# Two token mixtures of experts computed with the inner units on the partitions, W1 streamed tile by tile, and two reordered steps in attention

## The edit

The first product of a token tile swaps its sides. Four chunks of W1, 128 by 128, are the stationary side and the turned tokens move, so the result has the inner units on the partitions. The first bias then is one value per partition and goes into ScalarE's activation (Silu or Gelu straight from PSUM) or, for the gate of m = 0, into one VectorE instruction per chunk. The four turns of the result and their copy are gone, as are the bias adds on VectorE and the spread copies of the biases. W1 no longer lies in SBUF: SyncE reads each tile's expert number and streams its matrices (two for m = 0, one for m = 1, 256 KB each) into a ring of three slots. The W2 of m = 1 is loaded after the last stream of m = 0 has been issued, and no longer within the first attention. The loops of the token mixtures are one iteration shorter, since one stage less is in flight. In each attention step the third group of heads is attended to before the maxima are turned, ScalarE finishes its last exponentials before it copies the maxima, and VectorE adds the step's output before its last two reductions.

```diff
-        wa0, wb0, w20 = views([([E, F], F32), ([E, F], F32), ([E, FC, D], F32)])
-        b1row0, = views([([2, E, F], F32)], wide)
-        wa1, w21 = views([([E, F], F32), ([E, FC, D], F32)], wide)
-        b1row1, = views([([E, F], F32)], side)
-
-        tile_bufs = [([XG, D], F32), ([2, P], F32), ([2, F], F32), ([2, F], F32), ([2, F], F32), ([2, FC, P], F32),
-                     ([YT, D], F32)]
+        w20, w1ring0 = views([([E, FC, D], F32), ([WS, 2, F], F32)])
...
-                done = w_ld[e // 2]
-                if m == 0:
-                    sp.dma_start(wa0[:, e, :], W1a[e]).then_inc(done, 16)
-                    sp.dma_start(wb0[:, e, :], W1b[e]).then_inc(done, 16)
-                    sp.dma_start(w20[:, e], W2[e].rearrange("(c p) d -> p c d", p=P)).then_inc(done, 16)
-                else:
-                    sp.dma_start(wa1[:, e, :], e_w1[0][e]).then_inc(done, 16)
-                    sp.dma_start(w21[:, e], e_w2[0][e].rearrange("(c p) d -> p c d", p=P)).then_inc(done, 16)
+                w2, src = ((w20, W2), (w21, e_w2[0]))[m]
+                sp.dma_start(w2[:, e], src[e].rearrange("(c p) d -> p c d", p=P)).then_inc(w_ld[e // 2], 16)
+
+            def tile_weights(m):
+                ring, sources = ((w1ring0, (W1a, W1b)), (w1ring1, (e_w1[0],)))[m]
+                sp.wait_ge(prep[m].eid, m + 1)
+                for n in range(NTILE):
+                    e = sp.value_load(eid[0:1, n:n + 1], min_val=0, max_val=E - 1)
+                    if n >= WS:
+                        sp.wait_ge(moe[m].a_mm if m else moe[m].b_mm, m * NTILE + n - WS + 1)
+                    for i, src in enumerate(sources):
+                        sp.dma_start(ring[:, n % WS, i, :], src[bass.ds(e, 1)].rearrange("a p f -> (a p) f")
+                                     ).then_inc(w1_ld[n % WS], 16)
 
             def bias_rows(m):
-                if m == 0:
-                    sp.wait_ge(g.b1, 1)
-                    sp.dma_start(b1_dram, weT[0:3 * E * FC, :]).then_inc(g.b1_st, 16)
-                    sp.wait_ge(g.b1_st, 16)
-                n = 2 if m == 0 else 1
-                row0 = b1row0.rearrange("p n e f -> p (n e f)") if m == 0 else b1row1.rearrange("p e f -> p (e f)")
-                src = b1_dram[2 * E * FC * m:2 * E * FC * m + n * E * FC, :].rearrange("(a r) p -> a (r p)", a=1)
-                sp.dma_start(row0, src.to_broadcast([P, n * E * F])).then_inc(moe[m].row, 16)
...
-                    if l == 0:
-                        for e in ((0, 1), (2, 3), (4, 5), (6, 7), (), ())[b]:
-                            expert_weights(1, e)
-                        if b == 4:
-                            bias_rows(1)
+                    if l == 0 and b == 4:
+                        bias_rows(1)
...
             store_rows(0)
+            tile_weights(0)
+            for e in range(E):
+                expert_weights(1, e)
             combine_loads(0)
             attention(0)
             store_rows(1)
+            tile_weights(1)
...
                 def nonlinear(n):
-                    act.wait_ge(x.ab, m * NTILE + n + 1)
-                    if m == 0:
-                        act.activation(a32[:, n % 2, :], a32[:, n % 2, :], ACT.Silu).then_inc(x.act, 1)
-                    else:
-                        if n >= 2:
-                            act.wait_ge(x.t_mm, m * NTILE + n - 1)
-                        act.activation(u[:, n % 2, :], a32[:, n % 2, :], ACT.Gelu).then_inc(x.u, 1)
-
-                def u_out(n):
-                    act.wait_ge(x.t_mm, m * NTILE + n + 1)
+                    e = act.value_load(eid[0:1, n:n + 1], min_val=0, max_val=E - 1)
+                    bias = experts_col("e_b1" if m else "b1a")
+                    act.wait_ge(x.a_mm, m * NTILE + n + 1)
                     if n >= 2:
                         act.wait_ge(x.y_mm, m * NTILE + n - 1)
-                    act.activation(uT[:, n % 2].rearrange("p c t -> p (c t)"), bank[4 + n % 2][:], ACT.Copy
-                                   ).then_inc(x.uT, 1)
-
+                    for c in range(FC):
+                        chunk = bank[n % 2][:, c * P:(c + 1) * P]
+                        if m == 0:
+                            act.activation(a32[:, n % 2, c, :], chunk, ACT.Silu, bias=bias[:, bass.ds(e, 1), c]
+                                           ).then_inc(x.act, 1)
+                        else:
+                            act.activation(u[:, n % 2, c, :], chunk, ACT.Gelu, bias=bias[:, bass.ds(e, 1), c]
+                                           ).then_inc(x.u, 1)
+
+                act.wait_ge(prep[m].eid, m + 1)
                 x_out(0)
                 x_out(1)
                 nonlinear(0)
-                for n in range(NTILE + 1):
-                    if n >= 1:
-                        u_out(n - 1)
-                    if n + 2 < NTILE:
-                        x_out(n + 2)
+                for n in range(1, NTILE):
                     if n + 1 < NTILE:
-                        nonlinear(n + 1)
+                        x_out(n + 1)
+                    nonlinear(n)
...
                 def step(b, k, more_a, more_b):
                     if more_a:
                         part(b + 2, (k + 2) % RING, 0)
-                    if b:
-                        attended(b - 1, 1)
-                    if more_a:
                         part(b + 2, (k + 2) % RING, 1)
                     exps(b, 0)
                     exps(b, 1)
                     exps(b, 2)
                     normal_T(b + 1)
                     attended(b, 0)
-                    exps(b, 3, [0])
+                    exps(b, 3)
                     maxima_T(b + 1)
-                    exps(b, 3, [1, 2])
+                    attended(b, 1)
...
+                def gate(n, e):
+                    bias = experts_col("b1b")
+                    dve.wait_ge(x.b_mm, n + 1)
                     if n >= 2:
-                        dve.wait_ge(x.t_mm, m * NTILE + n - 1)
-                    dve.tensor_tensor(u[:, n % 2, :], a32[:, n % 2, :], b32[:, n % 2, :], ALU.mult).then_inc(x.u, 1)
-
-                def y_out(n):
+                        dve.wait_ge(x.y_mm, n - 1)
+                    for c in range(FC):
+                        dve.wait_ge(x.act, FC * n + c + 1)
+                        dve.scalar_tensor_tensor(out=u[:, n % 2, c, :], in0=bank[2 + n % 2][:, c * P:(c + 1) * P],
+                                                 scalar=bias[:, bass.ds(e, 1), c], in1=a32[:, n % 2, c, :],
+                                                 op0=ALU.add, op1=ALU.mult).then_inc(x.u, 1)
+
+                def y_out(n, e):
                     dve.wait_ge(x.y_mm, m * NTILE + n + 1)
                     if n >= YT:
                         dve.wait_ge(sct[n % YT], m * SCT[n % YT] + 16 * (n // YT))
-                    b2e = b2row[:, bass.ds(expert.pop(n), 1), :].rearrange("p a d -> p (a d)")
-                    dve.tensor_tensor(yt[:, n % YT, :], bank[7 if m == 0 else (7, 3)[n % 2]][:, 0:P], b2e, ALU.add
+                    b2e = b2row[:, bass.ds(e, 1), :].rearrange("p a d -> p (a d)")
+                    dve.tensor_tensor(yt[:, n % YT, :], bank[(7, 3 if m else 5)[n % 2]][:, 0:P], b2e, ALU.add
                                       ).then_inc(x.ye, 1)
 
                 dve.wait_ge(prep[m].eid, m + 1)
-                dve.wait_ge(x.row, 16 * (m + 1))
                 dve.wait_ge(x.b2row, 16 * (m + 1))
-                biased(0)
-                for n in range(NTILE + 2):
+                before = None
+                for n in range(NTILE + 1):
+                    e = dve.value_load(eid[0:1, n:n + 1], min_val=0, max_val=E - 1) if n < NTILE else None
                     if m == 0 and n < NTILE:
-                        gate(n)
-                    if n >= 2:
-                        y_out(n - 2)
-                    if n + 1 < NTILE:
-                        biased(n + 1)
+                        gate(n, e)
+                    if n:
+                        y_out(n - 1, before)
...
                     normalize(b + 1)
                     if more_b:
-                        for u in range(6, SUNITS):
+                        for u in range(6, 10):
                             reduce(b + 1, u)
+                    residual(b + 1)
+                    if more_b:
+                        reduce(b + 1, 10)
+                        reduce(b + 1, 11)
                         minus_max(b + 1)
-                    residual(b + 1)
...
                 def first(n):
-                    expert[n] = pe.value_load(eid[0:1, n:n + 1], min_val=0, max_val=E - 1)
+                    pe.wait_ge(w1_ld[n % WS], 2 * m * W1_LD[n % WS] + 16 * (2 - m) * (n // WS + 1))
+                    pe.wait_ge(x.xT, m * NTILE + n + 1)
+                    for i in range(2 - m):
+                        if n >= 2:
+                            read = (x.u if m else x.act, x.u)[i]
+                            pe.wait_ge(read, FC * (m * NTILE + n - 1))
```

(143 more changed lines are left out.)

9 lines of the change are left out of this document (removed).

## What the kernel has to compute

```python
# first layer: LoRA-adapted linear, then a gated mixture of experts, top 2 of 8
h  = x @ W_base.T + b_base + 2.0 * lora(x, As, Bs, cond)
xn = rmsnorm(h) * ln_w
we = top2_softmax(xn @ Wg + bg)                       # 8 experts, K = 2
x  = x + sum_e we[e] * ((silu(xn @ W1a[e] + b1a[e]) * (xn @ W1b[e] + b1b[e])) @ W2[e] + b2[e])
# second layer: a masked, conditioned linear, then two blocks
z = x @ mixed_weight(cond) + bias
for l in range(2):
    z = z + causal_attention(layernorm(z))            # 16 heads of 8 features
    h = layernorm(z)
    moe = token_moe if l == 0 else seq_moe            # gelu experts, 128 -> 512 -> 128, top 2 of 8
    z = z + moe(h)
return x + z
```

## The kernel as it stood

| stage, us from the span's start | us | PE busy | DVE busy | ACT busy | POOL busy | granted clock | DMA GB/s |
|---|---|---|---|---|---|---|---|
| start, routing of m = 0 (0 to 56.7) | 56.7 | 23.92 | 38.11 | 8.53 | 13.84 | 0.69 | 268 |
| tiles of m = 0 (to 188) | 131.3 | 128.41 | 104.56 | 58.69 | 71.39 | 0.98 | 38 |
| combining, norms (to 232) | 44.0 | 22.45 | 32.88 | 10.62 | 11.06 | 0.69 | 89 |
| attention 0 (to 377) | 145.0 | 119.36 | 99.59 | 75.00 | 49.82 | 0.96 | 109 |
| routing of m = 1 (to 405) | 28.0 | 7.94 | 16.99 | 1.61 | 3.75 | 0.50 | 17 |
| tiles of m = 1 (to 517) | 112.0 | 100.95 | 38.26 | 59.00 | 72.69 | 0.97 | 45 |
| combining, norms (to 557) | 40.0 | 15.76 | 26.95 | 10.53 | 12.72 | 0.59 | 104 |
| attention 1 (to 689) | 132.0 | 114.14 | 95.47 | 74.37 | 46.67 | 1.00 | 60 |
| sequence experts (to 765) | 76.0 | 64.79 | 25.25 | 29.21 | 1.56 | 0.96 | 125 |

### One profiled run, no edit

One profiled execution on the slowest core, in us unless ns is written; L12 is line 12 of the kernel. 1 busy time (PEld: TensorE's weight loads), 2 busy tenths in 40 slices (PEclk: granted clock), 3 DMA queues, 4 the chain that ended last, 5 costly groups with the idle time before them and its releaser, 6 DMA issues.

```text
span 765.4 us, 14071 instructions
## 1 busy us (share of the span) xinstructions
PE 597.7 (78%) x4513; PEld 428.1 (56%) x4513; DVE 478.1 (62%) x1231; ACT 327.6 (43%) x671; POOL 283.5 (37%) x373
## 2 busy tenths in 40 slices
PE   4629999997557988788528998972579999868897
PEld 3516666765444665465415666651446666646776
DVE  5867888875867777657572333326677777664222
ACT  1204444443323655455305555533135565554342
POOL 1323656654214323234205776743233333250000
PEclk9558999999679999999757999995699999998999
DMA  7961111111423575711101111114333233006452
GB/s 235 353 209 27 43 39 42 42 43 29 110 71 96 135 170 141 216 44 29 30 0 39 53 49 46 49 36 113 90 90 75 66 82 93 21 2 173 123 142 60
DMA packets 65413, 67.06 MB, mean 88 GB/s; under 512 B 9208, under 2 KB 55392, under 8 KB 63392
## 3 DMA queue, kind: packets, MB, share of 16 engines
q1 hardware_dynamic: 55616, 53.71, 25.1%
q0 software_dynamic: 4992, 10.23, 5.0%
q10 hardware_dynamic: 4736, 2.23, 1.1%
HBM read 51.02 MB, written 14.60 MB: 86 GB/s over the span
## 4 chain that ended last, share of the span: by engine, by line
PE 56%; DVE 17%; DMA 7%; ACT 6%; issue 5%; POOL 4%; SPq 4%; ACTq 1%; DVEq 0%; POOLq 0%
PE bank L1402 14%; PE bank L1422 8%; DVE arena L1119 5%; PE bank L1411 4%; PE bank L1693 4%; PE bank L1704 4%; PE bank L1490 3%; ACT arena L695 3%; PE bank L1508 3%; PE bank L1519 3%; DMA qp<-mT 2%; POOL arena L550 2%; PE bank L1537 2%; PE bank L1493 2%; DVE hn L869 1%
## 5 line engine op out<-in xcount | busy, mean ns | idle before, releaser
L1119 DVE TENSOR_REDUCE arena<-bank 128x2 f32<-128x512 f32 (+1 forms) x192 | 127.4, 687 | 45.5 <-PE bank L1493 45.3
L550 POOL TENSOR_SCALAR_AFFINE_SELECT arena<-arena 128x512 f32<-128x512 f32 x128 | 78.3, 635 | 167.3 <-ACT arena L695 167.3
L695 ACT ACTIVATE arena<-bank 128x512 f32<-128x512 f32 x192 | 100.8, 607 | 60.4 <-PE bank L1508 52.1
L1490 PE MATMUL bank<-kp,qp 128*128 128x256 bf16 (+1 forms) x512 | 75.0, 251 | 6.6 <-DVE hn L1098 3.3
L1402 PE MATMUL bank<-arena,kp 128*128 x156 | 77.2, 619 | 1.8 <-issue 1.1
L1508 PE MATMUL bank<-qp,kp 128*128 128x256 bf16 (+1 forms) x512 | 58.9, 253 | 14.3 <-DMA qp<-mT 8.7
L1009 DVE TENSOR_TENSOR arena<-bank,side 128x512 f32<-128x512 f32 x39 | 27.0, 692 | 64.2 <-PE bank L1402 64.2
L1493 PE MATMUL bank<-mask_q,ident_bf 128*128 128x256 bf16 (+1 forms) x192 | 60.5, 315 | 0.0
L1508 PEld LDWEIGHTS bank<-qp,kp 128*128 128x128 bf16 x512 | 41.3, 100 | 32.6 <-ACT arena L695 15.8
L506 POOL DMA_INDIRECT y_dram<-kp,sidx x39 | 38.4, 985 | 49.9 <-DVE kp L1024 49.9
L1490 PEld LDWEIGHTS bank<-kp,qp 128*128 128x128 bf16 x512 | 37.2, 99 | 29.1 <-DVE arena L1119 12.8
(11 more groups left out here) (215 smaller groups left out, 1212.4 us busy)
## 6 DMA issues: line engine op xcount, KB each, us to landing
wide<-in_e_w SPq DMA_DIRECT2D x48, 256.0 KB, 3.0
qk_dram<-arena SPq DMA_DIRECT2D x48, 128.0 KB, 1.8
wide<-b_dram SPq DMA_DIRECT2D x1, 4096.0 KB, 12.8
qp<-qk_dram SPq DMA_DIRECT2D x16, 192.0 KB
kp<-qk_dram SPq DMA_DIRECT2D x16, 192.0 KB
arena<-in_W1a SPq DMA_DIRECT2D x8, 256.0 KB, 7.1
arena<-in_W1b SPq DMA_DIRECT2D x8, 256.0 KB, 6.8
arena<-in_W SPq DMA_DIRECT2D x8, 256.0 KB, 7.4
```

The source lines that it names most:

```text
L550: pool.affine_select(out=v, in_=v, compare_op=ALU.is_ge, fill=0.0, base=0, pattern=[[0, HG], [1, P]], channel_multiplier=-1).then_inc(s.cu ...
L695: act.activation(prob[:, gr % 2, t * BLK:(t + 1) * BLK], bank[4 + t][:], ACT.Exp, scale=ATT_SCALE).then_inc(s.exp, 1)
L1119: dve.tensor_reduce(mmax[:, int(u >= 4), h:h + n], bank[2 + u % 2][:].rearrange("p (h k) -> p h k", h=n), AX.X, ALU.max).then_inc(s.red, 1)
L1490: pe.matmul(dst[:, j * keys:(j + 1) * keys], qp[:, r, h + t * P:h + (t + 1) * P], kp[:, r, h:h + keys], start=(j == 0), stop=False, skip_g ...
```

## Timing with the edit

The edit saved 5.7% of the run time.

The kernel after takes 723.34 us (median of 4 runs, 720.57 to 726.53) against 765.62 us before. The ratio is 0.9431, with a 95% interval of 0.9391 to 0.9472. The profiled execution took 720.57 us, with a span of 718.8 us.

What follows compares the result with a forecast made beforehand. The prediction took TensorE to bound the tiles of m = 0 and GpSimd to become the bound of m = 1. Gains of 12 + 8 + 8 + 5 - 2 = 31 us gave 734 us, range 716 to 754.

Steps and rivals of the forecast that it cites:

- The sum of 31 us: Whole kernel: the forecast's total gain, 12 + 8 + 8 + 5 - 2 = 31 us.
- a period of 2.78 us: Tiles of m = 0: TensorE's period falls from 3.16 to 2.78 us, 0.38 less per tile.
- 3 of its 15 us: Tiles of m = 0: 15 us over 39 tiles, taken as 12 for the expert number's reading and VectorE's load.
- the 2.5 that the forecast took: Tiles of m = 0: VectorE, with four gate instructions and the mixing, comes close to 2.5 us per tile.
- The tiles of m = 1: Second token mixture: GpSimd becomes the bound at 2.55 us per tile; 8 to 12 us won, taken as 8.
- an old pace of 2.87: Tiles of m = 1 before the change: 2.87 us per tile, from 112 us over 39.
- The 1.9 us of TensorE's work per tile: Tiles of m = 1: TensorE's sum falls to about 1.9 us, below GpSimd's 2.55.
- The first attention: Attention 0: weight loads standing before the tiny transfer of the maxima move away, 8 us less.
- The transfer of 7.93 us: Attention 0: the tiny transfer of the maxima took 7.93 us in one step, with weight loads before it.
- The order of the steps: Attention steps: ScalarE's 0.51 us of issuing and its copy leave the chain, about 0.4 us for 14 steps, 5 us.
- Combining after m = 0: Combining m = 0: may give back 2 us, as its loads queue behind W2.
- The way to a slower kernel: Tiles: late streams or delayed gathers, and expert-number reads draining TensorE, add 26 us, about 778 us; slower by over 0.3%: 0.05.

## Looking back

### Why the prediction came out right, and where its steps missed

The forecast was 734 us with a range of 716 to 754, and 723.34 us were measured, against 765.62 before. The sum of 31 us fell short of the 42 us gained.

- **The main cause** is the end of the four turns in the tiles of m = 0, where TensorE is the bound. These tiles went from 131.9 to 113.5 us, 18.4 of the 46.6 us between the two traces. With four turns per tile put back alone the stage took 129.7 us, 16.2 more, and the kernel 743.24 us, 20 more. The forecast derived a period of 2.78 us from the rows of before, and 2.79 was measured. It then took 3 of its 15 us off, for the reading of the expert number and for VectorE. Neither cost anything: TensorE shows no gap, and VectorE was busy for 1.8 us per tile on average, not the 2.5 that the forecast took. The stage gained 18.4, as the pipeline also runs empty sooner (from the start of the last tile's first product to the last scatter 6.0 us instead of 8.2), and about a dozen of the old tiles had taken 0.1 to 0.6 us more than 3.16. In the longest of these TensorE stood idle for up to 0.45 us right before the first product, where the old kernel already read the expert number: the read was moved, not added. Whether it is what held those tiles up isn't shown.
- **The tiles of m = 1** were forecast to end at GpSimd's pace of 2.55 us per tile, for 8 us. GpSimd's period is 2.56 and the gain 9.3 us. The size is partly luck: the forecast divided the whole stage by 39 and got an old pace of 2.87, while the old first products came 2.71 us apart, so the pace gave some 7 us and an earlier end of the stage the rest. The 1.9 us of TensorE's work per tile hold (1.89), but they are not the pace that it could keep. With nearly all gathers left out a tile took 2.12 us, with a gap of some 0.2 us before its second product, whose start came 0.79 us after ScalarE's last activation. The page "DMA: Bandwidth & Descriptors" of the Trainium skill (section "Latency and other measured facts") gives a `tensor_load` a floor of about 600 ns. The 0.79 us, in which the expert number is read, leave room for that, but no run here times the read by itself; most of it is hidden behind TensorE's earlier work.
- **The first attention** was to gain 8 us as weight loads left it. The size holds, the reason only in part, as it was the spread of the biases and hardly the weights. With weight loads and bias spread put back its reductions took 120.1 instead of 111.9 us, but 7.6 of the 8.2 fell into the one step with the 2 MB spread of the biases, and 0.6 into the four steps with 4 MB of weights. In the kernel before the spread's step was 5.55 us over the others and the weights added 0.9. The transfer of 7.93 us that the forecast started from stood in the spread's step: the line was read, but not which load was issued just ahead of it. The page "DMA: Bandwidth & Descriptors" of the Trainium skill (section "Queues, rings and completion order") says that each DMA engine takes a queue's descriptors in ring order. That the row maxima's transfer took 8.23 us behind the spread fits this only in part: half of it was issued in ScalarE's own queue, where no spread stood, and both halves came late, after 6.2 and 8.2 us instead of 1.9 and 2.2.
- **The order of the steps** was priced at 5 us. With the old order put back alone the kernel took 733.68 us, 10 more, of which the intervals leave 6 to 14. A middle step gives 0.33 us, near the 0.4 forecast, and the last step of an attention 1.0, which makes 5.4 us in both; some 1 us lies behind the last step of the second attention, and the rest isn't located. The forecast gave as the reason that ScalarE's 0.51 us of issuing and its copy leave the chain. The traces also show that TensorE's wait of 0.57 us for VectorE before each turn of the maxima is gone, and the run that undid the order on all three engines doesn't separate them.
- **Combining after m = 0** was to lose 2 us to the W2 loads. It didn't: 42.2 us before, 39.9 to 42.0 in the runs after. The start got 1.8 us shorter, which the sum had at zero.
- **The way to a slower kernel**, streams that come late or hold back the gathers, did not occur. With the streams left out the kernel took 725.46 us and the tiles of m = 0 kept their 113.5 us.

The gains don't add up in the first attention. The loads alone are worth 8.2 us of its reductions and the order alone 2.7, but both changes together gave 8.1: with the loads in place the new order has 120.1 us and the old one 120.0. The greater part of the difference lies in the step with the spread, which takes 20.75 us in the old order and 22.45 in the new. In both the transfer lands 12.9 us after the spread was issued, and from there to the next turn of the maxima the new order takes 13.5 us, the old one 12.1. While that transfer ends last, work that was moved ahead of it doesn't shorten the step; why the new order takes longer behind it was not tested. The opening of the attention, up to the second turn, was also 1.0 us shorter in the trace of the kernel before than in the others (24.1 against 25.1), for a reason that the traces don't give.

### What to carry to other kernels

When one engine's stream is gapless, count its instructions per period. The new period then follows from the old rows to 0.01 us, and deductions for other engines need a wait that shows them. Take the old period from one start to the next and not by dividing the stage, which also holds its start and its end. Next, compute the second engine's period, since it caps the gain; here GpSimd capped m = 1 at 2.56 us. If a tiny transfer on the chain waits long, look up which load was issued just ahead of it, in whichever queue: one wide spread can cost more than many weight loads.

### What the hardware showed that was not expected

Sixteen matrix instructions (eight float32 products, two instructions each) with 128 moving columns and a new stationary block per product (1.78 us) cost almost what four instructions with 512 columns did (1.72 us), so the reloading of weights was hidden to within 0.06 us. A stream at 230 GB/s beside gathers and scatters of 128 rows each left the tiles of m = 0 as long as they are at 63 GB/s, 113.5 us. An 8 KB transfer was late beside a 2 MB spread although it was issued in another queue: both halves of the row maxima's transfer, one in the queue of the spread and one in ScalarE's own, landed after 6.2 and 8.2 us instead of 1.9 and 2.2.
